# Owner list by GpSimd and TensorE, router rows centred, the last logits taken from x: a layernorm, recurrence and expert kernel on one core

## The chip, the cores and the metric

The kernel runs on one core of one Trainium2 chip. The metric is the device time of one execution in microseconds (us), lower is better. A core has TensorE (matrix products and transposes), VectorE, ScalarE, GpSimd (POOL in the rows), SyncE (a queue that starts transfers) and 16 DMA engines. Each engine works through its own program in order; semaphores are the only link between them.

## The reference, cut to what matters

Shapes: x and the context are 8 x 128 x 256 in float32, 1024 tokens of width 256; 16 experts of inner width 176, two chosen per token; one shared expert of inner width 352.

```python
x = x + tanh(g_xattn) * wkv(decay, first, k=layernorm(x), v=ctx)   # a recurrence over the 128 steps, per channel
xn = layernorm(x)                        # (x - mean) / sqrt(var + 1e-5), no gain, no bias
logits = xn @ gate_w.T                   # gate_w: 16 x 256
scores = softmax(logits); topk_w, topk_idx = top_k(scores, 2)
y = sum over the two chosen experts e of  topk_w * (silu(xn @ Wg[e]) * (xn @ Wu[e])) @ Wd[e]
y = y + (silu(xn @ Sg) * (xn @ Su)) @ Sd            # shared expert, all tokens
out = x + tanh(g_ffn) * y
```

The logits serve two ends: their order per token picks the two experts, and their differences, through exp, weigh them.

## The kernel before, in words

The tokens are worked on as 8 blocks of 128 (`NB`), in 4 chunks (`NCH`) of two blocks. The order of the work on each engine is written out by hand; nothing is scheduled by a planner.

**The front (about 53 us).** For each chunk c: VectorE takes mean and variance of x (`variance`), GpSimd makes 1/sqrt (`rsqrt`), ScalarE normalizes (`norm_in`), TensorE transposes keys and values (`turn_k`, `turn_v`), VectorE runs the recurrence as two scans (`sums`) and finishes it with GpSimd (`numerator`, `crosswise`), TensorE turns the result back (`turn_yw`) and VectorE adds it to x in the tile `x1` (`add_yw`, L868). The 16 x 256 router rows `gate_rows` are loaded by SyncE's queue (L290), turned by TensorE (L655) and kept as `gate_t` (L489).

**The router.** Of every chunk of `x1` mean and variance are taken again; `xn` is its layernorm (by ScalarE in `norm_xn`, for the last two blocks by VectorE in `norm_last_xn`, L885). SyncE stores each block of `xn` to DRAM (L299). TensorE turns `xn` into bank_x (`turn_xn`, L605), ScalarE copies it to `xnT` (`move_xnT`, L468), TensorE makes the logits (`logits`, L616), ScalarE copies them out (`move_logits`, L473) and VectorE takes the two largest (`choose`, L891 to L896).

**The list.** After the last chunk VectorE makes one-hot masks (L940, L943), TensorE counts ranks with `tri` and `ones` (L689, L691), VectorE turns them into a place for each of the 2048 (token, choice) pairs (L947 to L967) and into 16 one-hot matrices (L971), TensorE multiplies these with pair numbers (L699; GpSimd makes one factor at L398), and VectorE reads off `pair_u` and `token_u` (L975 to L980). Each expert's pairs fill half tiles of 64 rows; `ends` holds where each expert ends, and `owner` (48 half tiles) which expert owns each half tile. VectorE makes `owner` on one partition from a 48 x 16 comparison (L986 to L991).

**The experts.** 24 tiles of 128 rows. GpSimd gathers rows of `xn` (L402); TensorE turns them (`turn_x`, L711), multiplies (`gate_up`, L718 and L721), turns (`turn_h`, L728), multiplies (`down`, L737 and L740); ScalarE applies silu, copies the right half's weights (`right_gate_up`, L541) and the results (L535); GpSimd scatters them (L407). TensorE, ScalarE and VectorE read each tile's owner into a register (`value_load`).

**The shared expert.** `shared_up(b)` (24 matmuls, L634) and `shared_down(b)` (6 matmuls, L647) for 8 blocks, with `shared_silu` and `keep_shared` (L485) on ScalarE and `shared_h` (L879) on VectorE. Blocks 0 to 5 are fitted into waits of TensorE; blocks 6 and 7 come after the experts. `shared_up(4)` stands before the turn of the last `xn`, `shared_up(5)` after the ranks, `shared_down(5)` after the table.

## Time and profile before

| | us |
|---|---|
| median of 3 runs | 162.55 (161.96 to 163.85) |
| profiled execution, its time | 163.47 |
| its span, first to last instruction | 161.7 |
| front, to the start of the last `add_yw` | 53.27 |
| from there to the counts (`count_u`) | 9.50 |
| counts to the end of the table of pairs | 6.71 |
| table to the first expert product | 6.45 |
| expert tiles, to the start of `shared_up(6)` | 67.78 |
| end | 17.99 |

Busy over the span: TensorE 79%, VectorE 63%, GpSimd 48%, ScalarE 39%. TensorE's granted clock was 0.93 of full on the mean: it has two levels, 1.0 (2.4 GHz) and 0.5 (1.2 GHz).

How to read the rows: times are us from the span's start. PE is TensorE's matmuls, PEld its weight loads, DVE VectorE, ACT ScalarE, POOL GpSimd, SPq SyncE's queue. What stands in square brackets is the idle time before an instruction and who ended it. The tiles `e2v`, `den`, `num` and `yw` are parts of `xg`; `row_hot`, `tile_val`, `slot_e` and `esub` parts of `ex`.

### The profile page before, as it was taken

To read this page: it belongs to the slowest core of one execution; us is meant where nothing else is said; L and a number is where in the kernel's file an instruction comes from. 1 tells how busy PE (TensorE), PEld (TensorE's weight loads), DVE (VectorE), ACT (ScalarE), POOL (GpSimd) and SP (SyncE) were. 2 spreads that over 40 slices of the span, in tenths; PEclk is the share of its full clock that TensorE was granted. 3 is DMA by queue.
4 is the path that set the end of the run, shared out by engine and by line. 5 is a ranking of instruction groups with operands and counts; after the bars stand their busy time and mean duration, and the time that the engine had idled before them with its cause. 6 is when DMAs were issued, how large, how long until landed. Compare 5 with 4: busy or idle time off the path is not lost.

```text
span 161.7 us, 3059 instructions
## 1 busy us (share of the span) xinstructions
PE 127.2 (79%) x843; PEld 86.3 (53%) x844; DVE 102.2 (63%) x270; ACT 62.9 (39%) x131; POOL 77.6 (48%) x115
## 2 busy tenths in 40 slices
PE   0045651899899979876999999999999999999600
PEld 0034541799799958642355555545455554469400
DVE  1779989856998536983535463645555454535594
ACT  3253552104226131445555464545556464211000
POOL 2489658241363200247436776766676744242000
PEclk9999997559999995978999999999999999999985
DMA  3969999999873010003302333222222320111994
GB/s 85 329 229 379 288 232 272 228 282 223 278 175 133 4 65 2 0 21 108 99 11 90 97 101 97 97 78 97 90 91 97 97 97 32 65 69 39 305 301 165
DMA packets 17541, 22.46 MB, mean 139 GB/s; under 512 B 2316, under 2 KB 15740, under 8 KB 17532
## 3 DMA queue, kind: packets, MB, share of 16 engines
q1 hardware_dynamic: 14412, 15.78, 34.1%
q0 software_dynamic: 2304, 6.29, 12.1%
q10 hardware_dynamic: 816, 0.26, 0.7%
q8 instruction: 5, 0.08, 0.2%
q14 instruction: 4, 0.03, 0.1%
HBM read 17.09 MB, written 5.24 MB: 138 GB/s over the span
## 4 chain that ended last, share of the span: by engine, by line
PE 63%; DVE 12%; DMA 8%; ACT 5%; SPq 4%; issue 4%; POOL 3%; ACTq 1%; DVEq 0%; POOLq 0%
PE bank_g L718 18%; PE bank_l L737 7%; PE bank_h L737 7%; PE bank_in L711 5%; PE bank_g L634 5%; DMA gate_rows<-in_L_ffn_gate_w 4%; DMA xg<-y_rows 3%; PE bank_x L647 2%; PE bank_l L616 2%; PE bank_y L647 2%; PE bank_in L577 2%; PE bank_y L595 2%; PE bank_x L728 2%; PE bank_y L728 2%; PE bank_in L634 2%
## 5 line engine op out<-in xcount | busy, mean ns | idle before, releaser
L407 POOL DMA_INDIRECT y_rows<-yt,pair_u x24 | 23.6, 985 | 22.1 <-ACT yt L535 22.1
L718 PE MATMUL bank_g<-w_gu,xgT 128*64 x96 | 32.6, 462 | 0.7 <-ACT w_gu_right L541 0.7
L721 PE MATMUL bank_g<-w_gu_right,xgT 128*64 128x352 f32 x96 | 32.6, 462 | 0.0
L402 POOL DMA_INDIRECT xg<-xn_rows,token_u x24 | 23.4, 976 | 10.6 <-issue 6.4
L994 DVE COPY xgT<-bank_in 128x256 f32<-128x256 f32 x24 | 10.2, 425 | 24.2 <-PE bank_in L711 24.2
L541 ACT ACTIVATE w_gu_right<-w_gu 128x704 f32 x24 | 18.8, 789 | 9.3 <-issue 9.3
L718 PEld LDWEIGHTS bank_g<-w_gu,xgT 128*64 128x64 f32 x96 | 12.5, 136 | 12.3 <-issue 8.8
L1011 DVE COPY w_dn_right<-w_dn 88x512 f32 x24 | 11.0, 459 | 7.5 <-issue 7.3
L529 ACT ACTIVATE sg<-bank_g 128x176 f32<-128x176 f32 x24 | 7.6, 317 | 18.7 <-PE bank_g L721 18.7
L634 PEld LDWEIGHTS bank_g<-xnT,s_gu 128*128 128x128 f32 x96 | 13.5, 225 | 0.5 <-issue 0.4
L634 PE MATMUL bank_g<-xnT,s_gu 128*128 128x128 f32 x96 | 13.7, 308 | 0.0
L737 PE MATMUL bank_l<-w_dn,hT 88*64 x48 | 12.9, 392 | 0.5 <-DVE hT L1002 0.5
L740 PE MATMUL bank_l<-w_dn_right,hT 88*64 88x256 f32 x48 | 12.9, 392 | 0.0
L740 PE MATMUL bank_h<-w_dn_right,hT 88*64 88x256 f32 x48 | 12.9, 392 | 0.0
L737 PE MATMUL bank_h<-w_dn,hT 88*64 x48 | 12.9, 392 | 0.0
L721 PEld LDWEIGHTS bank_g<-w_gu_right,xgT 128*64 128x64 f32 x96 | 12.5, 136 | 0.0
L711 PEld LDWEIGHTS bank_in<-ident,xg 128*128 128x128 f32 x48 | 4.9, 143 | 13.8 <-issue 12.0
L634 PE MATMUL bank_in<-xnT,s_gu 128*128 128x128 f32 x96 | 12.2, 286 | 0.0
L634 PEld LDWEIGHTS bank_in<-xnT,s_gu 128*128 128x128 f32 x96 | 11.7, 202 | 0.0
L711 PE MATMUL bank_in<-ident,xg 128*128 128x128 f32 x48 | 10.8, 307 | 0.7 <-DMA xg<-xn_rows,token_u 0.6
L376 POOL TENSOR_TENSOR xg<-xg,aa 128x512 f32<-128x512 f32 x4 | 4.7, 1180 | 9.3 <-DVE aa L836 9.1
L587 PE MATMUL bank_in<-ident,xg 128*128 128x128 f32 x8 | 2.1, 424 | 7.9 <-DMA xg<-in_ctx 7.9
(146 smaller groups left out, 255.9 us busy)
## 6 DMA issues: line engine op xcount, KB each, us to landing
w_gu<-in_L_ffn_w_gate_up SPq DMA_DIRECT2D x4, 1408.0 KB
w_dn<-in_L_ffn_w_down SPq DMA_DIRECT2D x4, 704.0 KB
xg<-y_rows SPq DMA_DIRECT2D x7, 256.0 KB, 4.5
x<-in_x SPq DMA_DIRECT2D x4, 256.0 KB, 5.0
xn_rows<-xn SPq DMA_DIRECT2D x8, 128.0 KB, 5.3
out<-x SPq DMA_DIRECT2D x8, 128.0 KB, 2.1
xg<-in_ctx SPq DMA_DIRECT2D x3, 256.0 KB, 6.4
s_gu<-in_L_ffn_shared_gate_up SPq DMA_DIRECT2D x1, 704.0 KB, 6.5
```

What stands on the lines that cost most here:

```text
L402: pool.indirect_dma_start(xg[:, i % 4, :], None, xn_rows, bass.IndirectOffsetOnAxis(token_u[:, i:i + 1], 0)).then_inc(rows_gathered[i % 4] ...
L407: pool.indirect_dma_start(y_rows, bass.IndirectOffsetOnAxis(pair_u[:, i:i + 1], 0), yt[:, i % 2, :], None).then_inc(rows_scattered[i % 2], 16)
L529: act.activation(sg[:, par, :], gu_bank[par][:, 0:J], ACT.Silu).then_inc(sg_ready, 1)
L541: act.activation(w_gu_right[:, par], w_gu[:, bass.ds(expert, 1)].rearrange("p a c j -> p (a c) j"), ACT.Copy).then_inc(gu_right_ready, 1)
L634: mm = pe.matmul(sg_banks[b % 2][:, n, at:at + P], s_gu[:, k, n * SJ + at:n * SJ + at + P], xnT[:, b, k, :], start=(k == 0), stop=(k == DC ...
L711: mm = pe.transpose(t_bank[par][:, k * P:(k + 1) * P], xg[:, q4, k * P:(k + 1) * P], ident[:])
L718: pe.matmul(gu_bank[par][0:HT, 0:J2], xgT[:, par, k, 0:HT], w_gu[:, bass.ds(expert, 1), k, :].rearrange("p a j -> p (a j)"), start=(k == 0 ...
L721: mm = pe.matmul(gu_bank[par][HT:P, 0:J2], xgT[:, par, k, HT:P], w_gu_right[:, par, k, :], start=(k == 0), stop=(k == DC - 1))
L737: pe.matmul(yo_bank[par][0:HT, 0:D], hT[:, par, k, 0:HT], w_dn[:, bass.ds(expert, 1), k, :].rearrange("p a d -> p (a d)"), start=(k == 0), ...
L740: mm = pe.matmul(yo_bank[par][HT:P, 0:D], hT[:, par, k, HT:P], w_dn_right[:, par, k, :], start=(k == 0), stop=(k == 1))
L994: dve.tensor_copy(xgT[:, par].rearrange("p c t -> p (c t)"), t_bank[par][:, 0:DC * P]).then_inc(xgT_ready, 1)
L1011: dve.tensor_copy(w_dn_right[:, par], w_dn[:, bass.ds(expert, 1)].rearrange("p a c d -> p (a c) d")).then_inc(dn_right_ready, 1)
```

## The change

Four things:

1. **The owner list.** It is no longer made by VectorE. As soon as `ends` exists, GpSimd compares it with the partition number on all 128 partitions (`ended`, 128 x 16), adds the 16 columns in four halvings, and takes the minimum with 15: a column `owner_col`. TensorE turns the column into a row of bank_h, ScalarE copies it to `owner`. ScalarE makes the first two right-hand weight copies right then, ahead of the exponentials.
2. **Centred router rows.** The mean of each router row is subtracted (VectorE, `centre_router`), so that the layernorm's mean drops out of the product; `gate_rows` is loaded by ScalarE's queue, not SyncE's.
3. **The last chunk's logits** are made from `x1` turned by TensorE (`turn_x1`), not from its layernorm. They lack the factor 1/sqrt(var), which is positive and the same for a token's 16 logits, so the choice is unchanged; the factor is put on the differences ahead of exp.
4. **The last xn** is made by ScalarE after those logits, and moves with its turn behind the ranks; `shared_up(4)` moves behind the ranks too, `shared_down(4)` behind the table, and TensorE reads the first owner ahead of the first `turn_x`.

```diff
@@ sync @@
-            sp.dma_start(gate_rows[:], gate_w).then_inc(router_in, 16)
@@ gpsimd: constants @@
+                do(pool.iota(iota_p[:], pattern=[[0, 1]], base=0, channel_multiplier=1, **kw))
@@ gpsimd: after the last rsqrt @@
+            pool.wait_ge(ends_ready, 1)
+            settle()
+            do(pool.tensor_scalar(ended[:], ends[:, 1:NE + 1], iota_p[:, 0:1], None, ALU.is_le))
+            settle()
+            for n in (NE // 2, NE // 4, NE // 8, NE // 16):
+                do(pool.tensor_tensor(ended[:, 0:n], ended[:, 0:n], ended[:, n:2 * n], ALU.add))
+                settle()
+            pool.tensor_scalar(owner_col[:], ended[:, 0:1], float(NE - 1), None, ALU.min).then_inc(owner_col_ready, 1)
 
             pool.wait_ge(tile_hot_ready, 1)
@@ scalar @@
             act.dma_start(v_rows[:, 0:2, :], v_dram[:, 0:2, :]).then_inc(v_in[0], 16)
+            act.dma_start(gate_rows[:], gate_w).then_inc(router_in, 16)
@@
                 move_logits(c - 1)
+                if c == NCH - 1:
+                    act.wait_ge(x1_turned, 1)
+                    act.activation(xnT[:, NB - 2:NB], bank_x[:].rearrange("p (b c t) -> p b c t", b=2, c=DC),
+                                   ACT.Copy).then_inc(x1T_ready, 1)
+                    move_logits(c)
+                    norm_xn(NB - 2)
+                    norm_xn(NB - 1)
@@
             move_xnT(NCH - 1)
-            move_logits(NCH - 1)
-            keep_shared(NB - 4)
             shared_silu(NB - 3)
 
+            act.wait_ge(owner_turned, 1)
+            act.activation(owner[:], bank_h[0:1, 0:NHP], ACT.Copy).then_inc(owner_ready, 1)
+            act.wait_ge(owner_ready, 1)
+            act.wait_ge(experts_in, 16 * 8)
+            right_gate_up(0, 0)
+            right_gate_up(1, 1)
             act.wait_ge(esub_ready, 2)
@@ tensor @@
+            def turn_x1():
+
+                pe.wait_ge(x1_ready, NCH)
+                for n in range(2):
+                    for k in range(DC):
+                        at = (DC * n + k) * P
+                        mm = pe.transpose(bank_x[:, at:at + P], x1[:, NB - 2 + n, k * P:(k + 1) * P], ident[:])
+                mm.then_inc(x1_turned, 1)
@@
-            pe.wait_ge(router_in, 16)
+            pe.wait_ge(gate_centred, 1)
@@
             turn_yw(3)
+            turn_x1()
+            logits(3)
             shared_down(3)
-            shared_up(4)
-            turn_xn(3)
-            logits(3)
-            shared_down(4)
@@ after the ranks @@
+            shared_up(4)
+            turn_xn(3)
             shared_up(5)
+            pe.wait_ge(owner_col_ready, 1)
+            pe.wait_ge(ekv_ready, NCH)
+            pe.matmul(bank_h[0:1, 0:NHP], owner_col[:], ident[:, 0:NHP], start=True, stop=True).then_inc(owner_turned, 1)
@@ after the table @@
+            shared_down(4)
             shared_down(5)
@@
+            pe.wait_ge(owner_ready, 1)
+            pe.wait_ge(experts_in, 16 * 8)
+            first_owner = owner_of(0)
             turn_x(0, 0, 0, 16)
             turn_x(1, 1, 1, 16)
-            pe.wait_ge(owner_ready, 1)
-            pe.wait_ge(experts_in, 16 * 8)
-            edge(0)
+            gate_up(0, 0, first_owner)
+            turn_x(2, 0, 2, 16)
@@ vector @@
+            def centre_router():
+
+
+                dve.wait_ge(router_in, 16)
+                do(dve.bn_stats(gate_stats[:], gate_rows[:]))
+                settle()
+                do(dve.bn_aggr(gate_mean[:], gate_stats[:]))
+                settle()
+                dve.tensor_scalar(gate_rows[:], gate_rows[:], gate_mean[:, 0:1], None,
+                                  ALU.subtract).then_inc(gate_centred, 1)
@@
             input_variance(3)
+            centre_router()
             dve.wait_ge(u_exp_ready, 1)
             values(0)
@@
-            norm_last_xn()
-            shared_h(4)
             choose(NCH - 1)
@@
+            shared_h(4)
             shared_h(5)
-            dve.tensor_tensor(esub, lg[:], top[:, :, 0:1].to_broadcast([P, NB, NE]),
-                              ALU.subtract).then_inc(esub_ready, 1)
+            do(dve.tensor_tensor(esub, lg[:], top[:, :, 0:1].to_broadcast([P, NB, NE]), ALU.subtract))
@@
-            do(dve.tensor_tensor(ended, ends[0:1, 1:NE + 1].unsqueeze(1).to_broadcast([1, NHP, NE]),
-                                 iota_t[0:1, :].unsqueeze(2).to_broadcast([1, NHP, NE]), ALU.is_le))
-            settle()
-            do(dve.tensor_reduce(owner_f[:], ended, AX.X, ALU.add))
-            settle()
-            dve.tensor_scalar(owner[:], owner_f[:], float(NE - 1), None, ALU.min).then_inc(owner_ready, 1)
+            last = slice(NB - 2, NB)
+            dve.tensor_tensor(esub[:, last], esub[:, last], rstd[:, 1, last].unsqueeze(2).to_broadcast([P, 2, NE]),
+                              ALU.mult).then_inc(esub_ready, 1)
+            dve.tensor_tensor(etop[:, last], etop[:, last], rstd[:, 1, last], ALU.mult).then_inc(esub_ready, 1)
```

TensorE before, from the logits of the third chunk (first row) to the ranks, with `shared_up(4)`, the last turn of `xn`, the last logits and `shared_down(4)` ahead of the ranks (L689 is their first product, L691 follows):

```order
L616 MATMUL bank_l<-gate_t,xnT 128x16 x4
L595 MATMUL bank_y<-ident,xg 128x128 x4
L647 MATMUL bank_x<-s_dn,hsT 128x256 x3
L634 MATMUL bank_g<-xnT,s_gu 128x128 x12
L605 MATMUL bank_x<-ident,xn 128x128 x4
L616 MATMUL bank_l<-gate_t,xnT 128x16 x4
L647 MATMUL bank_y<-s_dn,hsT 128x256 x3
L689 MATMUL bank_l<-both,tri 128x144
```

TensorE now, the same place (L641 is `turn_x1`, L655 the logits, L726 the first product of the ranks):

```order
L655 MATMUL bank_l<-gate_t,xnT 128x16 x4
L622 MATMUL bank_y<-ident,xg 128x128 x4
L641 MATMUL bank_x<-ident,x 128x128 x4
L655 MATMUL bank_l<-gate_t,xnT 128x16 x4
L686 MATMUL bank_x<-s_dn,hsT 128x256 x3
L726 MATMUL bank_l<-both,tri 128x144
```

Between `turn_yw(3)` and the ranks there now stand 4 transposes, 4 logit products and one `shared_down`; one `shared_up`, the turn of `xn` and one `shared_down` have left.

TensorE before, from the last product of the ranks to the first turn of gathered rows (L711), the table being L699:

```order
L691 MATMUL bank_l<-both,ones 128x16
L634 MATMUL bank_in<-xnT,s_gu 128x128 x12
L699 MATMUL bank_l<-ex 128x32 x16
L647 MATMUL bank_x<-s_dn,hsT 128x256 x3
L711 MATMUL bank_in<-ident,xg 128x128 x4
```

TensorE now, the same place (L736 turns the owner column, L741 is the table, L754 the gathered rows, L788 reads the first owner):

```order
L728 MATMUL bank_l<-both,ones 128x16
L673 MATMUL bank_g<-xnT,s_gu 128x128 x12
L632 MATMUL bank_x<-ident,xn 128x128 x4
L673 MATMUL bank_in<-xnT,s_gu 128x128 x12
L736 MATMUL bank_h<-ident,owner_col 1x48
L741 MATMUL bank_l<-ex 128x32 x16
L686 MATMUL bank_y<-s_dn,hsT 128x256 x3
L686 MATMUL bank_x<-s_dn,hsT 128x256 x3
L788 TENSOR_LOAD owner
```

Between ranks and table TensorE had 12 products of `shared_up`; now it has 24, four transposes and the owner's. Behind the table it has two `shared_down`, where it had one.

ScalarE now, behind the last turned `xn` (L487); L551 copies the owner row, L512 and L513 are the owner's load and the weight copy, L504 is `keep_shared`:

```order
L487 ACTIVATE xnT<-bank_x 128x512
L500 ACTIVATE th<-bank_in 128x384
L551 ACTIVATE owner<-bank_h 1x48
L512 TENSOR_LOAD owner
L512 ISA x2
L513 ISA
L513 ACTIVATE w_gu_right<-w_gu 128x704
```

Before, those owner loads and copies came behind both exponentials, two table loads and `keep_shared(5)`.

## Rows read from the trace of the kernel before

**Rows 1.** Busy time by stretches; last come granted clock, DMA share, GB/s.
```profile
core 0: us, PE busy (x) PEld busy (x) DVE busy (x) ACT busy (x) POOL busy (x), PEclk, DMA share, GB/s
75.93:143.71 67.78, 67.33 (x476) 33.95 (x477) 35.10 (x98) 33.82 (x69) 41.08 (x43) 1.00 0.26 84
```

**Rows 2.** The chain, 54 to 74 us: start, length, what ran.
```profile
54.05 0.43 DVE stats L814
...
57.20 0.42 DVE xn L885
57.67 0.67 PE bank_x L605 x4
...
62.25 0.49 PE bank_l L691 x8
...
62.77 0.19 DVE count_u L947
...
66.96 2.52 PE bank_l L699 x16
...
70.65 2.74 PE bank_x L647 x6
```

**Rows 3.** Timeline, 60 to 77 us, some instructions of router, list and experts.
```profile
60.11 0.20 ACT L473 ACTIVATE lg<-bank_l 128x32 f32<-128x32 f32 x1 [1.15 <-PE bank_l L616]
61.92 0.33 PE L689 MATMUL bank_l<-both,tri 128*128 128x144 bf16 x1
65.86 1.04 POOL L398 TENSOR_TENSOR ex<-ex,pair_no 128x512 f16<-128x512 f16 x1 [9.02 <-DVE ex L967]
73.46 0.69 PE L711 MATMUL bank_in<-ident,xg 128*128 128x128 f32 x2
74.76 0.44 PE L711 MATMUL bank_in<-ident,xg 128*128 128x128 f32 x2 [0.61 <-DMA xg<-xn_rows,token_u]
75.93 0.51 PE L718 MATMUL bank_g<-w_gu,xgT 128*64 x1 [0.73 <-ACT w_gu_right L541]
```

**Rows 4.** The chain, 32 to 52 us: TensorE's shared work and a turn.
```profile
32.38 4.84 PE bank_g L634 x24
...
44.85 2.68 PE bank_g L634 x24
...
50.21 0.44 PE bank_x L605 x4
50.64 1.30 PE bank_y L647 x6
```

**Rows 5.** Busy time by stretches, cut where the granted clock changed.
```profile
57.27:60.67 3.40, 2.32 (x16) 2.00 (x17) 1.23 (x7) 1.26 (x3) 0.00 (x0) 1.00 0.22 77
60.67:64.09 3.42, 3.42 (x20) 2.92 (x19) 2.17 (x12) 0.47 (x1) 0.00 (x0) 0.50 0.01 2
70.92:74.33 3.41, 3.15 (x8) 1.65 (x7) 2.08 (x4) 2.37 (x5) 2.65 (x3) 0.50 0.25 77
```

**Rows 6.** Timeline, 1 to 40 us: the front, VectorE, GpSimd and the router rows.
```profile
6.24 0.46 SPq L290 DMA_DIRECT2D gate_rows<-in_L_ffn_gate_w  x1
10.85 0.69 DVE L827 TENSOR_TENSOR ex<-ex,bank_in 128x512 f32<-128x512 f32 x1 [0.91 <-ACT ex L458]
12.42 0.39 PE L655 MATMUL bank_l<-ident,gate_rows 16*128 16x16 f32 x2 [2.58 <-DMA gate_rows<-in_L_ffn_gate_w]
15.39 1.29 DVE L846 TENSOR_TENSOR pair_inv<-xg 128x256 f32<-128x256 f32 x1
22.55 0.75 DVE L868 SCALAR_TENSOR_TENSOR x<-bank_y,tg,x 128x512 f32<-128x512 f32 x1 [0.62 <-PE bank_y L595]
24.55 0.36 POOL L336 TENSOR_SCALAR neg_mean<-mv 128x2 f32<-128x2 f32 x1 [0.25 <-DVE mv L822]
24.99 0.31 POOL L337 TENSOR_SCALAR vpe<-mv 128x2 f32<-128x2 f32 x1
39.15 0.42 DVE L846 TENSOR_TENSOR pair_inv<-xg 128x256 f32<-128x256 f32 x1
```

More of the change, by code:

```diff
@@ L83, in gated_wkv_moe @@
         gate_rows = sb("gate_rows", [NE, D])
+        gate_stats = sb("gate_stats", [NE, 6])
+        gate_mean = sb("gate_mean", [NE, 2])
         gate_t = sb("gate_t", [P, DC, NE])
@@ L227, in gated_wkv_moe @@
         xnT_ready = sem("xnT_ready")
+        gate_centred = sem("gate_centred")
+        x1_turned = sem("x1_turned")
+        x1T_ready = sem("x1T_ready")
         gate_turned = sem("gate_turned")
@@ L243, in gated_wkv_moe @@
         indices_ready = sem("indices_ready")
+        ends_ready = sem("ends_ready")
+        owner_col_ready = sem("owner_col_ready")
+        owner_turned = sem("owner_turned")
         owner_ready = sem("owner_ready")
@@ L490, in move_gate, with right_gate_up @@
                                ACT.Copy).then_inc(gate_ready, 1)
+            def right_gate_up(i, par):
+                expert = act.value_load(owner[0:1, bass.ds(2 * i + 1, 1)], min_val=0, max_val=NE - 1)
+                act.activation(w_gu_right[:, par], w_gu[:, bass.ds(expert, 1)].rearrange("p a c j -> p (a c) j"),
+                               ACT.Copy).then_inc(gu_right_ready, 1)
             exp_decay()
@@ L524, in _ @@
             act.activation(first_act[:], neg_half[:, 0:1], ACT.Silu).then_inc(table_loaded, 1)
+            keep_shared(NB - 4)
             keep_shared(NB - 3)
@@ L535, in move_y @@
                 act.activation(yt[:, par, :], yo_bank[par][:, 0:D], ACT.Copy).then_inc(yt_ready, 1)
-            def right_gate_up(i, par):
-                expert = act.value_load(owner[0:1, bass.ds(2 * i + 1, 1)], min_val=0, max_val=NE - 1)
-                act.activation(w_gu_right[:, par], w_gu[:, bass.ds(expert, 1)].rearrange("p a c j -> p (a c) j"),
-                               ACT.Copy).then_inc(gu_right_ready, 1)
-            act.wait_ge(owner_ready, 1)
-            act.wait_ge(experts_in, 16 * 8)
-            right_gate_up(0, 0)
-            right_gate_up(1, 1)
             for i in range(4):
@@ L950, in _ @@
             settle()
-            do(dve.tensor_tensor_scan(ends[:, 1:NE + 1], ones_f[:], tiles_u[:], 0.0, ALU.mult, ALU.add))
-            settle()
+            dve.tensor_tensor_scan(ends[:, 1:NE + 1], ones_f[:], tiles_u[:], 0.0, ALU.mult,
+                                   ALU.add).then_inc(ends_ready, 1)
+            dve.wait_ge(ends_ready, 1)
             do(dve.scalar_tensor_tensor(slot_e, ends[:, 0:NE].unsqueeze(1).to_broadcast([P, NB, NE]), float(HT),
```

24 lines of the change are left out of this document (11 added, 13 removed).

## Prediction

> **What bounds the kernel now.** I read the stages first, by busy time in stretches. From 75.93 to 143.71 TensorE is busy 67.33 of 67.78 us at full clock [rows 1]; the change touches nothing there, so what it brings must come before 75.93. Then I read the chain of waits between the last `add_yw` and the first expert product, where every engine in turn is waited for [rows 2]. Three steps of it matter.
>
> The router step: x1 is there at 54.05, when VectorE starts its statistics; then come statistics, GpSimd's root and VectorE's last `xn`, and only at 57.67 does TensorE turn it. The logits are copied out at 60.11 + 0.20 = 60.31 [rows 2, 3]. 3.62 us of these 6.26 (54.05 to 57.67) stand ahead of the turn.
>
> The list step: counts begin at 62.77, the table ends at 66.96 + 2.52 = 69.48: 6.71 us [rows 2]. Nearly all is VectorE; TensorE's `shared_up(5)` lies beside it.
>
> The start of the experts: from 69.48 to 75.93, 6.45 us. The first gathered rows are turned at 73.46, the second at 74.76 to 75.20, when TensorE stops 0.73 us: by the row for ScalarE's weight copy, which itself waited for the owner list; it also has its own owner load there [rows 3].
>
> Also read: TensorE's granted clock. It was 1.00 from 57.27 to 60.67 with 2.32 us busy, much of it logits (16 columns each), then 0.50 from 60.67 to 64.09, and 0.50 again from 70.92 to 74.33 after the table [rows 5]. The price of a level: `shared_up` took 2.68 us at full clock, 4.84 in the half-clock part of the front; `shared_down` took 1.30 and 2.74 [rows 2, 4].
>
> **The change, part by part.** The sum is made against the profiled execution (163.47 us, span 161.7).
>
> (a) Logits from x. TensorE turns x1 at about 54.1 and not at 57.67; turn, copy, logits and copy out keep their length, 57.67 to 60.31. So the logits are there at about 56.7: **-3.6 us**. Statistics and root now lie beside it, as do the last two `xn` on ScalarE; they must be stored before the gather, which comes over 8 us later. ScalarE's `keep_shared(3)` waits behind them and nobody urgent waits for it.
>
> (b) To the counts. Before, 60.31 to 62.77 = 2.46 us: choice and masks, then the ranks from 61.92, 1.61 after the copy (at half clock) [rows 2, 3]. Now `shared_down(3)` stands between the logits and the ranks, and starts with the copy: at full clock its 1.30 ends before the masks, and the ranks are a little quicker: **-0.2**. At half clock its 2.74 delays the ranks by about 1.0, as an estimate.
>
> (c) Counts to table. VectorE's way stays 6.5 us. TensorE's way is new: `shared_up(4)`, the turn, `shared_up(5)` = 2.68 + 0.44 + 2.68 = 5.80 [rows 4], owner product 0.1 to 0.3, then 16 table products. No row shows those unheld (before, each followed VectorE); the nearest is the ranks' 8 products in 0.49 us at half clock, 0.06 each, up to 0.09 with the first [rows 2, 3]. 16 make 1.0 to 1.5; I take 1.4, since a full weight load goes with each. Less 0.2, as TensorE starts before VectorE reads the ranks: 7.2 against 6.71: **+0.5**. This is the give-back: before, a wait of TensorE hid `shared_up(4)`, now nothing does.
>
> GpSimd's owner chain: six small operations. Starts of such lie 0.44 us apart in one row pair [rows 6]: at most 2.6 us, from `ends` on (the third short operation, 0.6 us after the counts at 0.19 each), so done at 3.3, and GpSimd's factor of the table (1.04 us) [rows 3] is then ready at 4.4, before TensorE's 6.0. Nothing below nothing is possible here: hidden.
>
> (d) Table to experts. The owner row is on ScalarE about 1 us after `shared_up(5)`; both weight copies should end before the gather lands, and TensorE has its first owner. The products then start when the second rows are turned: 75.20 - 69.48 = 5.72 and not 6.45: **-0.7**. Two `shared_down` now lie ahead of the first turn: the first starts 1.17 us after the table (as at 70.65), two take 2.60 at full clock and end at 3.8, before the gathered rows at 3.98. At half clock they take 5.5, end at 6.6, and with the turns the products start near 7.8, 1.3 later than before. ScalarE's exponentials, two table loads and two `keep_shared` come behind those copies; the first silu is wanted only when the first expert product is done. I reckon them hidden, with little to spare (rival 6).
>
> (e) The front. `gate_rows` took 6.14 us from its issue at 6.24 on SyncE's queue and TensorE stood 2.58 us for it [rows 6]. On ScalarE's queue it is issued near 2.4; with the same 6.1 it lands at 8.5. VectorE's centring comes at 9.94: statistics 0.43, mean 0.1 to 0.2, subtraction at most 0.42 (the `xn` row, eight times the partitions) [rows 2]: 1.0 to 1.1 in a gap of 0.91 [rows 6]. VectorE, in whose timeline I found no other gap up to 21.9, is late by 0.1 to 0.2. TensorE is over 1 us earlier, which ends VectorE's wait of 0.62 at `add_yw` (22.55). But GpSimd's `rsqrt` after it had only 0.25 to wait and now has one more iota and the late scan ahead of it [rows 6]. So the earlier TensorE buys nothing there: **0**, between -0.2 and +0.2.
>
> Sum at full clock: -3.6 - 0.2 + 0.5 - 0.7 = **-4.0**.
>
> **The clock.** From 54.1 to the ranks, TensorE now has a turn (0.44), a wait for ScalarE, logits (short columns), `shared_down` and a wait: like the stretch 57.27 to 60.67, which was followed by the half level [rows 5]. I take one such stretch of about 3.4 us (the two in the rows are 3.42 and 3.41) falling onto (b) and (c), where TensorE is now the one waited for. It loses half of it, **+1.7**. Before, the same level cost little, because VectorE's work ran beside it.
>
> The Trainium skill, "TensorE: Matmul & The Clock Gate" (Part 1), says that the throttled state is the default and that activity releases it. This case's trace agrees: 0.50 after a thin stretch, 1.00 again after a full one.
>
> Net: -4.0 + 1.7 = -2.3 us. The profiled execution is 0.9 above the median of the three runs, so I apply the difference to the median: 162.55 - 2.3 = **160.2**.
>
> **A second price, GpSimd beside VectorE.** The same product of 128 x 256 took VectorE 1.29 us at 15.39, while GpSimd was at work, and 0.42 at 39.15 [rows 6]. In (c) up to five VectorE operations with two SBUF operands meet the six of GpSimd. If each waited out one of 0.36, VectorE's way would be 6.5 + 1.8 = 8.3 and the table 1.1 later than TensorE allows at full clock. The Trainium skill, "SBUF — State Buffer" (Who interferes with whom), states it as an exclusive lock, in which the second to come waits. With the half level in the same place the two costs overlap and only the greater counts.
>
> **The rivals.**
> 1. One half-level stretch before the table (forecast): 160.2, own range 159.3 to 161.0. Chance 0.43.
> 2. TensorE keeps its full level: 162.55 - 4.0 = 158.6. For it: where the stretch begins differs between executions. Against: the thin stretch is there in any case. 0.15.
> 3. A second half-level stretch, before the table or over the two `shared_down`: up to +1.7, so 161.9; about no change. For it: the stretch at 70.92, after the table's thin products [rows 5]. 0.22.
> 4. The shared port decides at full clock: 158.6 + 1.1 = 159.7; together with a half level that meets only part of it, up to 161.2. 0.08.
> 5. Slower: `gate_rows` lands late. VectorE works in order, so all of the front waits for it. Landing up to 10 costs nothing, each us after it costs one; the gain of 2.3 is used up from 12.2 on, and from 13.9 the kernel is over 1% slower. Landing as late as 14.4 would give 164.7. For it: before, it landed only at 12.4. Against: that was behind 1.8 MB of x and context, here behind 0.26 MB. 0.05.
> 6. The change doesn't shorten the path, because the gather waits for the stores of the last `xn` or the first silu for ScalarE: about 162.5. 0.03. A third half-level stretch, 163.6 and above, has the last 0.04.
>
> **How the numbers follow.** A measurement can tell about 1% (1.6 us) from no change. Faster by over that: most of 1 (0.38), 2 (0.15), a little of 3 (0.04), most of 4 (0.07): 0.64. Slower by over 1%: 0.05 from 5 and 6, some from the half levels: 0.07. Same: 0.29. The range, 158.4 to 162.7, reaches from case 2 to case 3 with the unknown of the front; about 0.15 is outside it.
>
> **What would show it.** The copy of the last logits at 56.7 to 57.3; counts between 59.0 and 60.2; the table's end between 66.2 and 68.5; TensorE, not VectorE, as the last one waited for at the table (its products close together); the first expert product 5.7 to 5.9 us after the table, with no idle time at it; the expert tiles again 67.8 us. I am wrong if the first VectorE product of the front starts later than 11.2, if the granted clock is 0.5 for more than about 4 us between 54 and 75, or if the two `shared_down` still run when the first gathered rows are there.

## The result and the profile after

| | before | after |
|---|---|---|
| median of 10 runs each, us | 163.84 (161.96 to 165.12) | 158.68 (157.88 to 161.40) |
| ratio | | 0.9724 [0.967, 0.9778] |
| profiled execution, its span | 163.47, 161.7 | 159.96, 158.2 |
| front, to the start of the last `add_yw` | 53.27 | 53.87 |
| from there to the counts | 9.50 | 6.23 |
| counts to the read of the table (`pad_val`) | 6.74 | 6.96 |
| from there to the first expert product | 6.42 | 5.61 |
| expert tiles | 67.78 | 67.74 |
| end | 17.99 | 17.8 |

The changed kernel is 2.8% faster: 160.2 was forecast, 158.7 came. The medians are over all ten executions; here and below, ratios leave out the executions over 1.5% above the fastest of their kernel, so the ratio is not that of the two medians. By the ratio the gain is 4.5 us, about twice the forecast 2.3, and part of that does not show in the two profiled executions, which lie 3.5 us apart. (In the table of before 6.71 and 6.45 were counted from the end of the last table product; here both columns go by the start of `pad_val`.)

The stages after, as windows of the changed kernel (columns: stretch, its length, busy time and count of TensorE, its weight loads, VectorE, ScalarE and GpSimd, granted clock, DMA share, GB/s):

```profile
53.87:60.10 6.23, 4.74 (x28) 3.85 (x29) 3.57 (x20) 2.36 (x5) 1.35 (x4) 0.78 0.13 45
57.30:60.70 3.40, 3.40 (x18) 2.77 (x17) 1.85 (x12) 1.58 (x4) 0.15 (x1) 0.50 0.22 77
60.10:67.06 6.96, 6.92 (x70) 6.61 (x70) 6.25 (x27) 1.61 (x4) 2.45 (x7) 0.95 0.00 1
67.06:72.67 5.61, 3.67 (x17) 2.60 (x17) 2.46 (x10) 4.77 (x8) 3.76 (x4) 1.00 0.20 56
72.67:140.41 67.74, 67.28 (x478) 34.10 (x477) 35.43 (x99) 34.47 (x71) 41.80 (x44) 1.00 0.26 85
```

The second row is one stretch at the half level, 3.4 us long, over `shared_down(3)`, the ranks and the start of `shared_up(4)`. The level of 70.92 to 74.33 [rows 5] has no counterpart: from the table to the end of the tiles the clock is 1.00. The last row answers to [rows 1].

The chain of waits between the last `add_yw` and the first expert products (start, length, engine and tile) answers to [rows 2]:

```profile
53.87 0.76 DVE x L913
54.67 0.67 PE bank_x L641 x4
55.37 0.61 ACT xnT L539
56.02 1.07 PE bank_l L655 x8
57.08 2.38 PE bank_x L686 x6
59.59 0.48 PE bank_l L728 x8
60.07 3.17 PE bank_g L673 x24
63.67 2.68 PE bank_in L673 x24
66.53 0.51 PE bank_l L741 x16
68.00 1.25 POOL xg L420
69.55 2.71 DMA xg<-xn_rows,token_u
```

Statistics, root and `xn` are gone from it; the turn follows x1 at once. `shared_down(3)` took 2.38 us (1.30 at full clock). The 16 table products are one piece of 0.51 us, where [rows 2] has 2.52.

The front's timeline answers to [rows 6] (start, length, engine, line, out<-in; in brackets the idle time before and who ended it):

```profile
10.80 0.67 DVE L872 TENSOR_TENSOR ex<-ex,bank_in 128x512 f32<-128x512 f32 x1
11.33 3.26 POOL L344 TENSOR_SCALAR vpe<-mv 128x2 f32<-128x2 f32 x1
11.40 1.21 DVE L878 TENSOR_TENSOR_SCAN bb<-decay_t,ex 128x516 f32<-128x516 f32 x1
12.54 1.20 DVE L881 TENSOR_TENSOR_SCAN aa<-decay_t,ex 128x516 f32<-128x516 f32 x1
13.66 0.84 DVE L888 SCALAR_TENSOR_TENSOR xg<-ex,u_exp,bb 128x256 f32<-128x256 f32 x2
...
15.76 1.04 POOL L377 TENSOR_TENSOR xg<-ex,u_exp 128x512 f32<-128x512 f32 x1
...
19.71 1.44 DVE L904 TENSOR_TENSOR xg<-xg,pair_inv 128x512 f32<-128x512 f32 x1 [2.48 <-POOL xg L391]
```

VectorE's first product of the front starts at 10.80 (10.85 before), so centring costs nothing here. What stands out is GpSimd's operation on 128 x 2 numbers that lasts 3.26 us, while VectorE scans; the same operation takes 0.22 elsewhere. Everything of GpSimd behind it is late, and VectorE waits 2.48 us for it at 19.71. The front is 0.6 us longer than in the profile of before.

### The profile page after: what moved, and what is told of

Its sections match the earlier page's. It is cut to its first block, busy times and chain, and to the rows that moved or that the text cites. A ratio compares the mean times of both kernels' runs of the same rounds, so it can differ in the third digit from the quotient of the medians.

```text
span 158.2 us, 3084 instructions
## 1 busy us (share of the span) xinstructions
PE 124.1 (78%) x849; PEld 84.5 (53%) x850; DVE 99.2 (63%) x270; ACT 64.4 (41%) x135; POOL 80.7 (51%) x122
## 4 chain that ended last, share of the span: by engine, by line
PE 61%; POOL 11%; DVE 10%; DMA 9%; issue 3%; ACT 2%; SPq 1%; DVEq 0%; ACTq 0%; POOLq 0%
PE bank_g L761 18%; PE bank_l L780 8%; PE bank_h L780 7%; PE bank_g L673 6%; PE bank_in L754 5%; PE bank_in L673 3%; DMA xg<-y_rows 3%; DMA cols<-in_L_xattn_time_first 3%; POOL vpe L344 3%; PE bank_l L655 2%; PE bank_x L686 2%; POOL rstd L346 2%; PE bank_y L771 2%; DMA xg<-xn_rows,token_u 2%; DVE x L1104 2%
## 5 line engine op out<-in xcount | busy, mean ns | idle before, releaser
L513 ACT ACTIVATE w_gu_right<-w_gu 128x704 f32 x24 | 18.9, 790 | 9.8 <-issue 8.9
L754 PEld LDWEIGHTS bank_in<-ident,xg 128*128 128x128 f32 x48 | 4.8, 141 | 13.4 <-issue 11.4
L673 PE MATMUL bank_in<-xnT,s_gu 128*128 128x128 f32 x96 | 11.4, 275 | 0.0
L754 PE MATMUL bank_in<-ident,xg 128*128 128x128 f32 x48 | 10.5, 301 | 0.8 <-DMA xg<-xn_rows,token_u 0.8
L673 PEld LDWEIGHTS bank_in<-xnT,s_gu 128*128 128x128 f32 x96 | 11.0, 192 | 0.0
L632 PE MATMUL bank_x<-ident,xn 128*128 128x128 f32 x16 | 2.9, 312 | 6.5 <-ACT xn L482 6.5
```

The source lines that it names most:

```text
L513: act.activation(w_gu_right[:, par], w_gu[:, bass.ds(expert, 1)].rearrange("p a c j -> p (a c) j"), ACT.Copy).then_inc(gu_right_ready, 1)
L673: mm = pe.matmul(sg_banks[b % 2][:, n, at:at + P], s_gu[:, k, n * SJ + at:n * SJ + at + P], xnT[:, b, k, :], start=(k == 0), stop=(k == DC ...
L754: mm = pe.transpose(t_bank[par][:, k * P:(k + 1) * P], xg[:, q4, k * P:(k + 1) * P], ident[:])
```

## The experiments

Twelve kernels ran in three groups (1 to 4, 5 to 8, 9 to 12), each group on one chip with the kernel before beside it. Ratios are to that kernel; the times of different groups are not compared, their ratios are. "Changed" is the kernel after, unedited.

**1. The owner list alone**, put into the kernel before: part 1 of the change, with its turn by TensorE, ScalarE's early weight copies and the first owner's load ahead of `turn_x`.

```diff
-            do(dve.tensor_reduce(owner_f[:], ended, AX.X, ALU.add))
...
-            dve.tensor_scalar(owner[:], owner_f[:], float(NE - 1), None, ALU.min).then_inc(owner_ready, 1)
...
+            do(pool.tensor_scalar(ended[:], ends[:, 1:NE + 1], iota_p[:, 0:1], None, ALU.is_le))
...
+            for n in (NE // 2, NE // 4, NE // 8, NE // 16):
+                do(pool.tensor_tensor(ended[:, 0:n], ended[:, 0:n], ended[:, n:2 * n], ALU.add))
...
+            pe.matmul(bank_h[0:1, 0:NHP], owner_col[:], ident[:, 0:NHP], start=True, stop=True).then_inc(owner_turned, 1)
```

> The kernel before with the owner list alone moved (GpSimd's column, TensorE's turn, ScalarE's copy and early weight copies, TensorE's early load of the first owner). Theory: the parts add, and this one is worth only what lies between the table and the first expert product: 6.45 us becomes 5.6 to 5.8, the first product is no longer waited for by a load, and the time falls by 0.6 to 0.8 us (ratio about 0.996). GpSimd's six operations stay out of the way: counts to table 6.7 us as before. Rival (shared port): they hold up VectorE's operations with two operands in SBUF, counts to table grows to 7.2 or more, and the gain is gone.

Measured: 164.07 against 164.63, 0.9991 [0.9939, 1.0043]. Table to first product took 5.85 us, 0.6 less than before, and counts to table 6.77 (6.74 before), so GpSimd's chain beside VectorE costs next to nothing. But the total stood still; 0.6 to 0.8 us were expected. Two windows of this kernel show where time was lost in one execution:

```profile
69.50:79.80 10.30, 8.60 (x26) 4.12 (x28) 3.66 (x12) 3.71 (x8) 6.94 (x7) 0.51 0.27 77
75.34:144.93 69.59, 69.26 (x478) 34.68 (x477) 35.41 (x99) 33.80 (x69) 41.53 (x44) 0.97 0.24 82
```

The half level after the table lasts 10.3 us and reaches into the tiles, which take 69.6 us. This profile is the longest execution of this kernel, so it shows what can happen, not the mean; that the same loss holds the median still is argued (see 8), not shown.

**2. The rest alone**: logits from x, centred rows, order of the shared parts. It is the changed kernel with the edit of 1 taken back; the first weight copies come after ScalarE's table loads.

```diff
-            do(pool.tensor_scalar(ended[:], ends[:, 1:NE + 1], iota_p[:, 0:1], None, ALU.is_le))
...
+            do(dve.tensor_reduce(owner_f[:], ended, AX.X, ALU.add))
...
+            dve.tensor_scalar(owner[:], owner_f[:], float(NE - 1), None, ALU.min).then_inc(owner_ready, 1)
...
             keep_shared(NB - 3)
+            right_gate_up(0, 0)
+            right_gate_up(1, 1)
```

> The changed kernel with the owner list made as before (by VectorE on one partition, behind the exponentials' differences; ScalarE's weight copies behind both table loads). The centring, the logits from x and the moved shared work stay. Theory: start of the last add_yw to the counts 6.2 us (9.5 before), counts to table 6.9; the table to the first product 6.5 us and more, because two table loads and two copies of ScalarE now stand ahead of the weight copies; time 2.5 to 3.5 us under before (ratio 0.980 to 0.985). Rival: the two parts only work together, since ScalarE's weight copies come so late without the early owner that the first product is 8 us or more behind the table, and most of the gain is lost.

Measured: 0.9774 [0.971, 0.9839], a little more gain than the 0.980 to 0.985 expected, with the interval over it. So about four fifths of the gain is this part's (2.3% of 2.8%, the two intervals overlapping). No run parts the centred rows, the logits from x and the moved shared work; the rows of the result put the 3.6 us on the logits. Windows of this kernel:

```profile
65.53:72.41 6.88, 3.66 (x16) 2.60 (x17) 4.85 (x14) 5.04 (x9) 4.73 (x5) 0.99 0.19 57
72.41:141.57 69.16, 68.84 (x477) 34.37 (x477) 35.10 (x98) 33.83 (x69) 41.14 (x43) 0.98 0.26 82
72.40:75.60 3.20, 3.19 (x12) 1.10 (x12) 0.97 (x2) 0.32 (x1) 1.66 (x2) 0.50 0.45 120
```

Table to first product is 6.88, and again a half level covers the first expert tile (last row), and the tiles are 1.4 us longer than the changed kernel's.

**3. VectorE waits for GpSimd's last input root** ahead of its scans, to test whether these hold it.

```diff
             values(0)
+            dve.wait_ge(rstd_ready, NCH)
             settle()
             summed = sums(0)
```

> The changed kernel, with VectorE waiting for GpSimd's last input root ahead of the first scans. Theory (shared port): in the profile of the changed kernel one GpSimd operation on 128x2 took 3.27 us (0.22 elsewhere) while VectorE ran two-operand work without a gap, and the front was 0.6 us later than before. Here that operation takes 0.2 to 0.3 us and all four of this root end by 12.6 us; the scans start about 1 us later than 11.4. The next GpSimd operation (128x512) then meets the scans and is held in its turn, so the end of the front is within 1 us of the changed kernel's. Rival (GpSimd is slow there for a reason of its own, instruction fetch or transfers in flight): the operation takes about 3 us here too.

Measured: 0.9787 [0.9681, 0.9893], no gain; the first `add_yw` starts at 23.30, as late as in the changed kernel's first profile (23.34). Timeline of this kernel at the place of the 3.26 us:

```profile
11.49 0.22 POOL L344 TENSOR_SCALAR vpe<-mv 128x2 f32<-128x2 f32 x1
11.79 0.71 POOL L346 TENSOR_TENSOR rstd<-vpe,neg_half 128x2 f32<-128x2 f32 x1
...
12.73 1.04 POOL L377 TENSOR_TENSOR xg<-ex,u_exp 128x512 f32<-128x512 f32 x1
12.81 2.05 DVE L878 TENSOR_TENSOR_SCAN bb<-decay_t,ex 128x516 f32<-128x516 f32 x1 [1.18 <-POOL shift L348]
```

GpSimd's small operations take 0.22 and 0.71 as elsewhere: it was VectorE's run that held them. The expectation had GpSimd's next operation held in its turn; instead it takes 1.04 as elsewhere, and the scan beside it takes 2.05 instead of 1.21. The time went from one engine to the other, and VectorE's wait of 1.18 came on top.

**4. TensorE kept at work in its waits** around the last logits, with products that nobody reads (**6** is the same kernel again, beside the changed one).

```diff
+            def fill(n):
+                for _ in range(n):
+                    pe.matmul(bank_g[:, 0, 0:P], ones[:], tri[:], start=True, stop=True)
...
+            fill(10)
             turn_x1()
+            fill(10)
             logits(3)
             shared_down(3)
+            fill(4)
```

> The changed kernel with 24 short products into a free bank (ones by tri, 128 columns, bf16) in TensorE's waits around the turn of x1 and the logits and ahead of the ranks. Theory (clock): the half-level stretch at 57 to 61 us does not come, shared_down(3) takes 1.3 us and not 2.4, shared_up(4) 2.7 and not 3.2, and the counts to the table stays near 6.9; 0.5 to 1.0 us gained where the changed kernel has that stretch, less about 0.3 for products that delay the turn or the logits. Rival: the half level there costs nothing, since VectorE's masks and places bound these stages at either clock: no difference, or a loss of 0.3.

Measured: 158.45, 0.9694 [0.9604, 0.9785], with the clock at 1.00 from front to end of the tiles. The ratio is not below the changed kernel's 0.9724 by more than the interval, so this run alone shows no gain, and its front fell among the long ones (`vpe` held 2.43 us). The late stages: below, under 6.

**5. The changed kernel again**, beside 6 to 8 on one chip.

> The changed kernel itself, word for word, as the control of the three beside it on the same chip. Both theories: ratio to before 0.968 to 0.978. It tells how far one execution's profile differs from the next: by the shared-port theory the GpSimd operation of the fourth input root that meets the first scans is held, and which of its four operations that is decides between about 1 us and about 3 us; the first add_yw then starts at 22.0 to 22.3 or at 23.3. Rival: the 3.27 us of the first profile belongs to the changed kernel, and it is 3 us here too.

Measured: 158.89, 0.9681 [0.9647, 0.9715]. Its windows:

```profile
51.49:58.48 6.99, 5.50 (x28) 4.54 (x29) 3.57 (x20) 2.24 (x5) 1.35 (x4) 0.69 0.13 42
58.48:66.32 7.84, 7.80 (x70) 7.49 (x70) 6.24 (x28) 1.60 (x4) 2.45 (x7) 0.84 0.00 1
54.20:60.90 6.70, 6.70 (x32) 5.97 (x32) 3.50 (x20) 1.65 (x4) 2.10 (x8) 0.50 0.13 43
```

The front is 51.49 long, 2.4 less than in the first profile of the same kernel, but the half level now covers 6.7 us, and the two late stages are 14.8 us instead of 13.2. The front in this execution, GpSimd's timeline:

```profile
11.39 1.62 POOL L346 TENSOR_TENSOR rstd<-vpe,neg_half 128x2 f32<-128x2 f32 x1
...
13.59 1.33 POOL L377 TENSOR_TENSOR xg<-ex,u_exp 128x512 f32<-128x512 f32 x1
```

Here another operation is held, for 0.9 us (1.62 instead of 0.71), and the 128 x 512 one starts at 13.59 and not at 15.76. Nothing in the program differs. The first `add_yw` starts at 21.69 (22.0 to 22.3 was expected) and at 23.34 in the first profile: 1.65 of the 2.4 us. The other 0.73 come later, in `shared_up(0)`, as TensorE's timelines show (this execution, then the first profile's):

```profile
31.59 3.84 PE L673 MATMUL bank_g<-xnT,s_gu 128*128 128x128 f32 x24
```

```profile
33.23 4.57 PE L673 MATMUL bank_g<-xnT,s_gu 128*128 128x128 f32 x24
```

At full rate it takes 2.84 in this view (9), so what differs is how far into it TensorE works at the lower rate. The held operation alone does not set the front's length.

**6. The filled kernel again** (edit 4).

> The changed kernel with the 24 filling products again, now beside the changed kernel on one chip. Theory (the half level costs about 0.9 us in the changed kernel: 13.17 us from the last add_yw to the table's end against 12.23 with filling): the ratio lies 0.003 to 0.006 under that of the changed kernel beside it, and the clock is 1.00 from 40 us to the experts. Rival: the lower time of the first filled run was a quick front only; then both ratios agree within 0.002.

Measured: 157.35, 0.9549 [0.9512, 0.9586], against 0.9681 for 5 on the same chip: filling is worth 1.3% in this comparison of few executions (four and five). That is 0.013 and not the 0.003 to 0.006 of the theory: more than one short stretch explains, and nearer to the price of the long one (1.6%). Its windows, to be laid beside those above:

```profile
53.07:58.54 5.47, 4.96 (x52) 4.18 (x50) 3.57 (x20) 2.29 (x5) 1.35 (x4) 1.00 0.08 26
58.54:65.31 6.77, 6.73 (x70) 6.36 (x69) 6.25 (x27) 1.60 (x4) 2.44 (x7) 1.00 0.07 22
65.31:70.86 5.55, 3.67 (x17) 2.60 (x17) 2.46 (x10) 4.91 (x8) 3.70 (x4) 1.00 0.21 56
```

Last `add_yw` to table is 12.24 us at full clock (12.24 and 12.25 in 4, 9 and 11), 13.19 with one half-level stretch (13.20 in 7), 14.83 with one of 6.7 us (14.83 in 3 too). So the stretch costs 0.95, the long one 2.6; this holds in all eight profiles of the whole change.

**7. A shorter chain on GpSimd**: VectorE makes `vpe` and `neg_mean` of the fourth input root.

```diff
             input_variance(3)
+            dve.wait_ge(var_ready, NCH)
...
+            dve.tensor_scalar(vpe[:, pair], mv[:, pair, 1], EPS, None, ALU.add).then_inc(vpe_ready, 1)
+            dve.tensor_scalar(neg_mean[:, pair], mv[:, pair, 0], -1.0, None, ALU.mult).then_inc(vpe_ready, 1)
             centre_router()
```

> The changed kernel, where VectorE makes the two short operands of the fourth input root (variance plus epsilon, minus the mean), so that GpSimd has two operations there and not four. Theory (shared port): the root operation starts at 10.8 to 11.0, ahead of the first scan, no 128x2 operation is held for over 2 us, GpSimd's first 128x512 product starts by 13.8 us (15.76 in the first profile of the changed kernel), the first add_yw by 22.4; VectorE is 0.2 us later. Time 0.3 to 0.8 us under the changed kernel's. Rival: the held time only moves on to the next GpSimd operation; the first add_yw at 23.3 again, no gain.

Measured: 159.8, 0.9748 [0.9711, 0.9786], no gain, though the first `add_yw` started at 22.26 in its profile, as the theory had it. GpSimd's timeline:

```profile
10.66 0.69 POOL L350 TENSOR_TENSOR rstd<-vpe,neg_half 128x2 f32<-128x2 f32 x1
11.42 3.30 POOL L352 TENSOR_TENSOR shift<-neg_mean,rstd 128x2 f32<-128x2 f32 x1
14.68 1.03 POOL L381 TENSOR_TENSOR xg<-ex,u_exp 128x512 f32<-128x512 f32 x1
```

The hold fell on the next operation, `shift`. In every profile except that of 3 at least one of GpSimd's operations beside the scans is held, and not always the same. The medians of 7 and 5 differ by 0.7% the wrong way; I have no row that explains that.

**8. The kernel of 1, filled** behind the table and ahead of the first `turn_x`.

```diff
             mm.then_inc(table_ready, 1)
...
+            for _ in range(16):
+                pe.matmul(bank_g[:, 0, 0:P], ones[:], tri[:], start=True, stop=True)
...
             first_owner = owner_of(0)
+            for _ in range(24):
+                pe.matmul(bank_g[:, 0, 0:P], ones[:], tri[:], start=True, stop=True)
```

> The kernel before with the owner list alone moved, and 40 short filling products of TensorE: 16 behind the table, 24 ahead of the first turn of gathered rows. Theory (clock): the owner list alone brought nothing (ratio 0.9991) because the half level, granted after the thin products of the table, ran on into the first expert tiles, which took 1.8 us more (69.6 against 67.8 us in its profile). With filling the clock is 1.00 there and the ratio is 0.994 to 0.997. Rival: the first product is not on the path at all, since tiles are bound by gathers or ScalarE early on; ratio 0.999 again.

Measured: 161.89, 0.987 [0.983, 0.9911], more than the 0.994 to 0.997 expected; tiles 67.7 us, the half level only from 69.1 to 72.5. So with filling the tiles lose nothing, and the gain over 1 (1.2%, across two chips) is of the size of the 1.9 us that the tiles of 1 had more. How much of it the filling behind the table would bring in the kernel before, without the owner list, no run shows: 10 fills at other places as well.

**9. The kernel of 4, filled at the front too.**

```diff
             turn_yw(0)
+            for _ in range(15):
+                pe.matmul(bank_g[:, 1, 0:P], ident[:], ident[:], start=True, stop=True)
             turn_xn(0)
+            for _ in range(2):
+                pe.matmul(bank_g[:, 1, 0:P], ident[:], ident[:], start=True, stop=True)
```

> The changed kernel with the 24 late filling products and, new, 15 products of ident by ident (float32, 128 columns, into a free bank) in TensorE's wait of 6.5 us ahead of the first turn of xn, and 2 behind that turn. Theory (clock): there the products run at half rate in every profile so far (turn 1.1 us and not 0.66, logits 1.89 and not 1.07, shared_up(0) 4.4 to 5.0 and not 2.7), though the granted clock of the rows reads 1.00; VectorE stands 2.9 us for shared_up(0). With filling they run at full rate, the last add_yw starts near 49.5 to 50.5 (51.5 to 53.9 in the changed kernel's profiles), ratio to before 0.935 to 0.945. Rival: the rate there is the start's own and not a matter of work done before; the filling changes nothing, or delays the turn: ratio 0.955 to 0.965.

Measured: 157.6 (154.94 to 158.92), 0.9527 [0.9409, 0.9645]. TensorE's timeline of this kernel, then that of 6 at the same place:

```profile
20.41 4.97 PE L705 MATMUL bank_g<-ident 128*128 128x128 f32 x30
26.94 0.66 PE L632 MATMUL bank_x<-ident,xn 128*128 128x128 f32 x4 [1.55 <-ACT xn L482]
...
28.28 1.07 PE L655 MATMUL bank_l<-gate_t,xnT 128*128 128x16 f32 x8 [0.24 <-ACT xnT L487]
```

```profile
27.63 1.11 PE L632 MATMUL bank_x<-ident,xn 128*128 128x128 f32 x4 [6.50 <-ACT xn L482]
29.43 1.89 PE L655 MATMUL bank_l<-gate_t,xnT 128*128 128x16 f32 x8 [0.69 <-ACT xnT L487]
```

In the profile of the kernel before, the same work at the same place takes as long as in 6, and there the granted clock is on record at the half level:

```profile
26.56:36.80 10.24, 8.36 (x38) 7.96 (x39) 7.35 (x15) 1.89 (x4) 4.85 (x8) 0.50 1.02 251
```

```profile
27.76 1.11 PE L605 MATMUL bank_x<-ident,xn 128*128 128x128 f32 x4 [5.31 <-ACT xn L463]
29.56 1.89 PE L616 MATMUL bank_l<-gate_t,xnT 128*128 128x16 f32 x8 [0.69 <-ACT xnT L468]
```

With filling the turn takes 0.66 and not 1.11, the logits 1.07 and not 1.89; the last `add_yw` starts at 48.60, 2.9 to 5.3 us earlier than in 5 and in the changed kernel's first profile. That profile is this kernel's shortest execution. The ratio of 0.935 to 0.945 that was expected did not come, and whether the front's filling holds in the median is open: 0.9527 and the 0.9549 of 6 can't be told apart.

**10. The kernel before, filled** in the front by the 15 and 2 products of 9, ahead of the last logits and behind the table.

```diff
             turn_xn(3)
+            fill(10)
             logits(3)
...
             mm.then_inc(table_ready, 1)
+            fill(16)
```

> The kernel before with filling products alone: the same 17 at the front, 10 ahead of the last logits, 16 behind the table. It asks how much of the filling's gain is independent of the change. Theory: the front gains 2.5 to 3.5 us here too; behind it little (the half level cost the kernel before 0.4 to 0.6 us late, where VectorE was waited for): ratio 0.975 to 0.985. Rival: the late filling gains as much here as in the changed kernel, about 1.3%: ratio 0.965 to 0.97.

Measured: 162.47, 0.9824 [0.9702, 0.9946], as the theory had it; the last `add_yw` starts at 50.36, 2.9 us earlier. The filling helps the kernel before as well; what remains between 10 and 9 on the same chip, about 4.9 us, is the change's, as far as the two fillings do the same (both ratios are known to 0.012 only, and the late filling stands at other places). The profile shows the half level again from 29.4 to 32.9 and, in spite of the 16 products behind the table, from 67.0 to 77.3.

**11. VectorE makes all of the fourth root but the power**, in the kernel of 9, and waits for the power before its scans.

```diff
...
             values(0)
+            dve.wait_ge(pow_ready, 1)
+            dve.wait_ge(rstd_ready, NCH - 1)
+            dve.tensor_tensor(shift[:, 0, pair], neg_mean[:, pair], rstd[:, 0, pair], ALU.mult).then_inc(rstd_ready, 1)
             settle()
             summed = sums(0)
```

> The kernel with all filling, where of the fourth input root GpSimd makes the power alone and VectorE the rest, with a wait for the power ahead of the first scan. Theory (shared port): no GpSimd operation of 128x2 meets the scans, the first add_yw starts at 21.7 to 22.3, and the chance of a late front (23.3) is gone: 0.2 to 0.8 us under the kernel with all filling. Rival: GpSimd's first 128x512 product takes its place as the one held, up to 14.6 us, and VectorE's extra 0.3 us are lost: no gain or 0.3 us slower.

Measured: 157.7, 0.9608 [0.9506, 0.9711], no gain over the 0.9527 of 9; the first `add_yw` started at 21.95, as expected. GpSimd's timeline:

```profile
11.62 3.10 POOL L385 TENSOR_TENSOR xg<-ex,u_exp 128x512 f32<-128x512 f32 x1 [0.36 <-DVE ex L893]
```

Now the large operation itself is held (1.04 us elsewhere).

**12. The kernel of 2, filled** as in 4.

```diff
+            fill(10)
             turn_x1()
+            fill(10)
             logits(3)
             shared_down(3)
+            fill(4)
```

> The changed kernel with the owner list as before and the 24 late filling products. With the filled changed kernel (ratio 0.955) beside it, it gives the owner list's worth at full clock. Theory: table to first product 6.9 to 7.2 us, since ScalarE's weight copies follow both table loads, against 5.6: the owner list is worth 1.2 to 1.6 us here, more than the 0.7 us forecast, because the delayed exponentials stand ahead of the copies; ratio 0.963 to 0.968. Rival: it is worth 0.7 us; ratio 0.958 to 0.960.

Measured: 158.72, 0.9706 [0.9644, 0.9768], a little above the 0.963 to 0.968 expected, with the interval over it. Its window from the table to the first product, clock at 1.00:

```profile
64.84:71.70 6.86, 3.74 (x17) 2.61 (x17) 4.86 (x14) 5.03 (x9) 4.71 (x5) 1.00 0.18 57
```

6.86 against 5.55 in 6: the owner list shortens this stage by 1.3 us when the rest of the change is there, by 0.6 when it is not (1). The rest of the change without the list makes this stage longer, 6.86 against 6.42 before.

## Why the prediction was right, and where its sizes were off

The direction, the mechanism and the range held (158.4 to 162.7); the gain was about twice the forecast. That the time lies in the range is in part luck: with a gain of 4.5 us the forecast's own base of 162.55 gives 158.1 (162.55 x 0.9724), just below it. And 158.7 is the time of rival 2 (158.6), whose condition did not hold: the profiled execution has the one half-level stretch of rival 1, the forecast, whose own range of 159.3 to 161.0 the median missed by 0.6. Step by step:

**(a) Logits from x, -3.6.** Right to the tenth. From VectorE's statistics to the logits' end was 54.05 to 60.31 = 6.26 us before; from the end of the last `add_yw` it is 54.65 to 57.32 = 2.67 now.

**(b) To the counts, -0.2 at full clock.** Logits to counts was 2.46, is 2.78 in the changed kernel's profile with the half level over it, and 2.0 at full clock in 6: -0.5.

**(c) Counts to table, +0.5.** This term failed. The 16 table products were taken at 1.4 us, from the ranks at half clock; unheld they took 0.51, 0.03 each. Counts to table is 6.77 at full clock in 4 and 6, VectorE's own way, as before. So nothing is given back: TensorE, with `shared_up(4)`, the turn and `shared_up(5)` in this stretch, arrives as VectorE does. Even with the half level it was hardly late, as these rows of the changed kernel's timeline show:

```profile
63.06 3.54 DVE L1020 TENSOR_SCALAR ex<-iota_r,row_f 128x128 f16<-128x128 f16 x16
66.46 0.56 PE L741 MATMUL bank_l<-ex 128*128 128x32 f16 x16
```

VectorE's last one-hot ends at 66.60, TensorE started its products at 66.46.

**(d) Table to experts, -0.7.** Measured -0.8 (6.42 to 5.61). The two `shared_down` ended before the gathered rows, the exponentials stayed hidden.

**(e) The front, 0 +/- 0.2.** The centring cost nothing, and `gate_rows` took 5.4 us from its issue at 2.4, so rival 5 fell. But the front varied by over 2 us between executions of one program (53.87 and 51.49): 1.65 by what the scans hold of GpSimd's work, 0.73 by how long TensorE's half rate reaches into `shared_up(0)`. That was in no term. Held operations stand in the kernel before too (`rstd` 1.74 us in its profile), and the first `add_yw` starts at 21.9 to 22.6 in the four profiles on the kernel before (before, 1, 8, 10) and at 21.5 to 23.3 in the profiles that have the changed front as it is. A hold of over 2 us on these small operations (3.26, 2.43 in 4) stands only among the latter, so that the change makes it more likely is not ruled out.

**The clock, +1.7.** Its place and length were right: one stretch, 57.3 to 60.7. Its price was too high: half of 3.4 us was taken, 0.95 was lost. At full clock TensorE has to wait for VectorE anyway: in 6 `shared_down(3)` ends at 57.67 and the masks for the ranks are there at 57.94; in the changed kernel's profile they are there at 58.74 and `shared_down(3)` ends at 59.47. So part of the stretch's 1.7 us only fills that wait, and part is hidden behind VectorE's way to the table. When it lasted 6.7 us (5), it cost 2.6. That is rival 3's condition, a second stretch before the table, and it was met in two profiles of the changed arrangement (3 and 5); by the prediction's own sign of being wrong (half level for more than about 4 us between 54 and 75) these two count against it.

**The sum at full clock, -4.0**, was -4.8: -4.0 from the last `add_yw` to the table (16.24 to 12.24) and -0.8 behind it. With 0.95 for the clock it makes -3.9, and 0.6 of longer front in this pair of profiles, less 0.2 at the end, leaves the 3.5 seen.

**What the prediction left out.** It treated the half level after the table [rows 5] as a cost of its rivals only and not as one that the change could remove. In the kernels without the whole change, 1, 2 and 10, it reached the first expert tiles, which took 69.6, 69.2 and 69.7 us. In all eight profiles with the whole change (the first, 3 to 7, 9, 11) the tiles took 67.7 to 68.3, with no stretch between the table and their end; with filling it no longer reached them in 1 and 2 either (67.7 in 8, 67.6 in 12). The profile of before had escaped it: 67.78. That would explain why the gain of the ratio is 1 us more than that of the pair of profiles; no other execution of the kernel before has a profile to show it. One reason for the short tiles of the changed kernel could be that `shared_down(4)` now fills TensorE's wait behind the table, but 2 has it too and still showed a late stretch. That TensorE waits longer ahead of the first product in 2, where the weight copies come late, does not explain it either: 12 has the same late copies, the same 6.86 us and nothing filled behind the table, and no late stretch; what it has more is filling ahead of the ranks. And 10, filled behind the table, kept the stretch. What decides it stays open, with one profile each.

**The rival of a shared port (4).** Refuted at its place: GpSimd's owner chain ran from 60.82 to 62.6, each of its operations in 0.24 to 0.34 us, and VectorE's way kept its 6.8 us. First and last of the chain:

```profile
60.82 0.34 POOL L408 TENSOR_SCALAR ended<-ends,iota_p 128x16 f32<-128x16 f32 x1 [3.37 <-DVE ends L999]
62.39 0.24 POOL L413 TENSOR_SCALAR owner_col<-ended 128x1 f32<-128x1 f32 x1
```

In the front one engine does hold up the other. The Trainium skill, "SBUF — State Buffer" (Who interferes with whom), calls it an exclusive lock; 3 agrees (GpSimd's small operations are not held while VectorE stands still), and 7 and 11 show that a GpSimd operation can stay held through several VectorE instructions in a row.

**The base.** The forecast was laid on the median of three runs, 162.55; over ten it is 163.84. Part of the distance between the forecast and the gain of 4.5 us was hidden by that: on 163.84 the forecast would have been 161.5.

**The faster version.** The filled kernels beat the kernel before and, where both ran on one chip, the changed one: 0.9549 [0.9512, 0.9586] against 0.9681 [0.9647, 0.9715]. The kernel of 9 has the shortest execution, 154.94.

## What to carry to other kernels

Where order is all that a chain needs, take it from data that is ready first, and put the scale on later, where it is cheap: the statistics leave the path and cost nothing beside it. On such thin chains TensorE's waits have a second price, the half level that follows them and slows whatever comes next; products that nobody reads, put into the waits, bought 1.3% in the one comparison on one chip. And give a new order of work a look at each wait it leaves behind: the same owner list shortened its stage by 0.6 us alone, with no gain in the total, and by 1.3 us behind the new order.

## What the runs showed of the hardware

- Between two back-to-back scans and two fused operations of VectorE, one GpSimd operation on 128 x 2 numbers lasted 3.26 us instead of 0.22; in another execution of the same program (5) another one was held, 1.62 us instead of 0.71. Moving work only moved which one (3.30 on `shift`, 3.10 on the 128 x 512 product).
- 16 float16 products of 128 x 32 with a full weight load each, unheld, took 0.51 us, 0.03 each at full level.
- The granted clock of a profile can miss a half level in the front: that of 6 reads 1.00 up to the end of the tiles, while its products take 1.11 and 1.89 us, as in the kernel before, where the clock on record is 0.50, and 0.66 and 1.07 in 9. The time of known products is the better witness there.
- Filling the front did not always hold: in the profile of 11 the clock was 0.51 from 28.4 to 35.3, in that of 9 it was not. Why is open.
